# Small copies shared between two engines, and a new order around them, in a conditional mix with low-rank adapters

### What does this kernel compute?

```python
def reference(x, itok_B_0_15, itok_B_3_7, L0_cond_weights, L1_cond_A, L1_cond_B):
    # x: (64, 128, 2048) float32; both index lists: 64 integers
    # weights: (16, 128, 128); A: (8, 2048, 16); B: (8, 16, 2048)
    W = L0_cond_weights[itok_B_0_15]
    x = x + jnp.einsum('bct,bcd->bdt', x, W)
    B_sel = L1_cond_B[itok_B_3_7]
    A_sel = L1_cond_A[itok_B_3_7]
    Bx = jnp.einsum('bni,bri->bnr', x, B_sel)
    return x + jnp.einsum('bnr,bor->bno', Bx, A_sel) * 1.0
```

### Which lines change?

Of the sixteen quadrant copies of a lot, VectorE keeps the four of the first batch; ScalarE makes the other twelve, two behind each of six of its evictions (`spread_v`). Two semaphores stand in place of one. The up products of a batch come after the first quarter of the next batch, and those of a lot's last batch ahead of the next `down`. VectorE loads the adapter's register in each pick, directly behind an add, and no longer four at once ahead of the lot's first add. GpSimd picks the lot's W first and its four B behind them. At the start, the indices and the W of the first four batches are loaded through ScalarE's DMA queue in place of SyncE's, and all turns of half of A's terms come together, behind the third and the fourth batch.

```diff
-            def load_w(b):
-                which = sp.value_load(cond_sb[0:1, b:b + 1], min_val=0, max_val=S - 1)
-                sp.dma_start(w_first[b][:, :], mix_w[:, bass.ds(which, 1), :].rearrange("c s d -> c (s d)")
-                             ).then_inc(w_first_loaded[b], 16)
...
-            sp.dma_start(cond_sb[:, :], condition).then_inc(cond_loaded, 16)
             sp.dma_start(x_sb[0][:, :EARLY], x[0, :, :EARLY]).then_inc(x_loaded[0], 16)
-            sp.dma_start(adapter_sb[:, :], adapter).then_inc(adapter_loaded, 16)
-            sp.wait_ge(cond_loaded, 16)
-            load_w(0)
             sp.dma_start(x_sb[0][:, EARLY:], x[0, :, EARLY:]).then_inc(x_rest_loaded, 16)
+            load(1, 1)
             load_a(0)
-            load_w(1)
-            load(1, 1)
+            load(2, 2)
             load_a(1)
-            load_w(2)
-            load(2, 2)
-            load_w(3)
             load(3, 3)
             sp.dma_start(b_all[:, :], down_b.rearrange("p a k r -> p (a k r)")).then_inc(b_loaded, 16)
             sp.dma_start(w_all[:, :], mix_w.rearrange("c s d -> c (s d)")).then_inc(w_loaded, 16)
...
+            def lot_step(lot):
+
+                b = lot * LOT
+                select_w(b + 1, 1)
+                select_w(b + 2, 0)
+                select_w(b + 3, 1)
+                for t in range(LOT):
+                    select_b(b + t, t, lot)
...
-            for b in range(LOT, Y_SLOTS):
-                select_w(b, b % 2)
-                select_b(b, b % LOT, 1)
+            select_w(LOT, 0)
+            lot_step(1)
             with pool.Fori(1, BODIES) as i:
-                for k in range(Y_SLOTS):
-                    select_w(i * Y_SLOTS + k, k % 2)
-                    select_b(i * Y_SLOTS + k, k % LOT, i * 2 + k // LOT)
+                for half in range(2):
+                    select_w(i * Y_SLOTS + half * LOT, 0)
+                    lot_step(i * 2 + half)
...
-            def up(b, t):
-                pe.wait_ge(v_ready, b + 1)
+            def wait_for_v(lot, t):
+                if t == 0:
+                    pe.wait_ge(v_first_ready, lot + 1)
+                else:
+                    pe.wait_ge(v_other_ready, (LOT - 1) * lot + t)
+
+            def up(lot, t):
+                b = lot * LOT + t
+                wait_for_v(lot, t)
                 pe.wait_ge(a_ready, b + 1)
                 wait(pe, z_done, b)
...
-            def lot_step(lot, half, landed):
+            def lot_step(lot, half, landed, first=False):
+
 
                 before = half * LOT
                 for t in range(LOT):
                     b = lot * LOT + t
-                    for q in range(QUARTERS):
-                        mix(b, before + t, q, landed)
-                        if t == 0 and q == 0:
-                            down(lot - 1, 1 - half)
-                    up(b - LOT, t)
+                    mix(b, before + t, 0, landed)
+                    if t > 0:
+                        up(lot - 1, t - 1)
+                    else:
+                        if not first:
+                            up(lot - 2, LOT - 1)
+                        down(lot - 1, 1 - half)
+                    for q in range(1, QUARTERS):
+                        mix(b, before + t, q)
...
-            turn(0)
-            turn(1)
             for q in range(QUARTERS):
                 mix(2, 2, q, 16)
-            turn(2)
-            turn(3)
-            mix(3, 3, 0, 16)
-            mix(3, 3, 1)
-            turn(4)
-            turn(5)
-            mix(3, 3, 2)
-            mix(3, 3, 3)
-            turn(6)
-            turn(7)
+            for a in range(4):
+                turn(a)
+            for q in range(QUARTERS):
+                mix(3, 3, q, 16)
+            for a in range(4, ADAPTERS):
+                turn(a)
             pe.wait_ge(stacked_dve, ADAPTERS)
             pe.wait_ge(stacked_act, ADAPTERS)
-            lot_step(1, 1, 32)
+            lot_step(1, 1, 32, True)
             with pe.Fori(1, BODIES) as i:
                 for half in range(2):
                     lot_step(i * 2 + half, half, i * 32 + half * 16 + 16)
+            up(LOTS - 2, LOT - 1)
             down(LOTS - 1, 1)
             for t in range(LOT):
-                up_by_bank(WHOLE + t, t)
+                up_by_bank(LOTS - 1, t)
...
+            def spread_v(lot, t, half):
+
+                if (t, half) == (1, 0):
+                    act.wait_ge(v_step, STEPS * (lot + 1))
+                for quad in (2 * half, 2 * half + 1):
+                    terms = v_pair if quad < 3 else v_three
+                    last = nc.scalar.copy(v_terms[t][Q * quad:Q * (quad + 1), :], terms[Q * t:Q * (t + 1), :])
+                if half == 1:
+                    last.then_inc(v_other_ready, 1)
+
+            def lot_step(lot, half, stored=0):
+                b, k = lot * LOT, half * LOT
+                for t in range(LOT):
+                    for q in range(QUARTERS):
+                        keep(b + t, k + t, q, stored)
+                        if 2 <= t * QUARTERS + q < 2 * LOT:
+                            spread_v(lot - 1, (t * QUARTERS + q) // 2, q % 2)
+
+            def load_w(b):
+                which = act.value_load(cond_sb[0:1, b:b + 1], min_val=0, max_val=S - 1)
+                act.dma_start(w_first[b][:, :], mix_w[:, bass.ds(which, 1), :].rearrange("c s d -> c (s d)")
+                              ).then_inc(w_first_loaded[b], 16)
+
...
+            act.dma_start(cond_sb[:, :], condition).then_inc(cond_loaded, 16)
+            act.dma_start(adapter_sb[:, :], adapter).then_inc(adapter_loaded, 16)
             act.wait_ge(warm_set, 1)
             nc.scalar.copy(act_first[:, :], warm[:, 0:1])
-            keep(0, 0, 0)
-            keep(0, 0, 1)
+            act.wait_ge(cond_loaded, 16)
+            for b in range(LOT):
+                load_w(b)
+            for q in range(QUARTERS):
+                keep(0, 0, q)
             repeat_term(0, 1)
-            keep(0, 0, 2)
-            keep(0, 0, 3)
+            keep(1, 1, 0)
+            keep(1, 1, 1)
             repeat_term(0, 2)
+            keep(1, 1, 2)
+            keep(1, 1, 3)
+            keep(2, 2, 0)
+            keep(2, 2, 1)
+            repeat_term(1, 1)
+            keep(2, 2, 2)
+            keep(2, 2, 3)
+            repeat_term(1, 2)
+            for a in range(4):
+                stack(a)
             for q in range(QUARTERS):
-                keep(1, 1, q)
-            repeat_term(1, 1)
...
+                keep(3, 3, q)
+            for a in range(4, ADAPTERS):
+                stack(a)
             act.wait_ge(stacked_act, ADAPTERS)
-            for k in range(LOT, Y_SLOTS):
-                for q in range(QUARTERS):
-                    keep(k, k, q)
+            lot_step(1, 1)
             with act.Fori(1, BODIES) as i:
-                for k in range(Y_SLOTS):
-                    for q in range(QUARTERS):
-                        keep(i * Y_SLOTS + k, k, q, i * 16)
+                for half in range(2):
+                    lot_step(i * 2 + half, half, i * 16)
+            for t in range(1, LOT):
+                for half in range(2):
+                    spread_v(LOTS - 1, t, half)
...
-                for t in range(LOT):
-                    own = slice(Q * t, Q * (t + 1))
-                    for quad in range(LOT):
-                        terms = v_pair if quad < 3 else v_three
-                        last = nc.vector.tensor_copy(v_terms[t][Q * quad:Q * (quad + 1), :], terms[own, :])
-                    last.then_inc(v_ready, 1)
-
-            def adapter_of(b):
-                return dve.value_load(adapter_sb[0:1, bass.ds(b, 1)], min_val=0, max_val=ADAPTERS - 1)
-
-            def pick_a(which, s):
+                for quad in range(LOT):
+                    terms = v_pair if quad < 3 else v_three
+                    last = nc.vector.tensor_copy(v_terms[0][Q * quad:Q * (quad + 1), :], terms[0:Q, :])
+                last.then_inc(v_first_ready, 1)
+
+            def pick_a(b, s):
+                which = dve.value_load(adapter_sb[0:1, bass.ds(b, 1)], min_val=0, max_val=ADAPTERS - 1)
                 nc.vector.tensor_copy(a_sel[s][:, :], a_flat[:, bass.ds(which * T, T)]).then_inc(a_ready, 1)
...
-            def lot_step(lot, half):
-
-                b, k = lot * LOT, half * LOT
-                which = [adapter_of(b - LOT + t) for t in range(LOT)]
-                finish(b - LOT - 1, (k - LOT - 1) % Y_SLOTS)
-                lot_rest(b, k, lot - 1, which)
-
-            def lot_rest(b, k, lot, which):
-                pick_a(which[0], 0)
-                pick_a(which[1], 1)
-                split_v(lot)
-                finish(b - 4, (k - 4) % Y_SLOTS)
-                pick_a(which[2], 0)
-                finish(b - 3, (k - 3) % Y_SLOTS)
-                pick_a(which[3], 1)
-                finish(b - 2, (k - 2) % Y_SLOTS)
+            def lot_step(lot, half, first=False):
+
+                b, k = (lot - 1) * LOT, (1 - half) * LOT
```

(56 more changed lines are left out.)

### Where does the old version spend its time?

The page is one execution under the profiler, slowest core; times in us unless marked ns, Lnnn a source line. Parts: engine busy times, 40 slices in busy tenths (PEclk is TensorE's granted clock), DMA queues, the critical chain, the costliest instruction groups (busy, mean ns, idle before and its releaser), DMA issues.

```text
span 412.1 us, 13780 instructions
## 1 busy us (share of the span) xinstructions
PE 372.4 (90%) x5259; PEld 357.7 (87%) x5259; DVE 285.6 (69%) x497; ACT 162.6 (39%) x270; POOL 91.7 (22%) x205
## 2 busy tenths in 40 slices
PE   8698997999989999999989999999989999999923
PEld 5598997898989898998989998998979998999923
DVE  2733947767594957768495967769495966769695
ACT  3574442434244342534335342434334342434300
POOL 2540303113030313113040313113040313203000
PEclk9899999999999999999999999999999999999975
DMA  6993598898989999898989989898989989896558
GB/s 229 419 392 110 185 350 336 288 415 328 384 336 363 388 324 394 299 418 322 371 351 362 403 311 397 308 401 330 369 342 363 411 316 398 282 408 265 229 205 281
DMA packets 21477, 137.87 MB, mean 335 GB/s; under 512 B 2388, under 2 KB 2900, under 8 KB 5460
## 3 DMA queue, kind: packets, MB, share of 16 engines
q1 hardware_dynamic: 21460, 137.64, 87.2%
HBM read 70.52 MB, written 67.11 MB: 334 GB/s over the span
## 4 chain that ended last, share of the span: by engine, by line
DVE 33%; PE 32%; DVEq 16%; issue 13%; DMA 2%; POOL 1%; SPq 1%
PE y_ps L265 18%; DVEq L455 16%; DVE v_terms L451 14%; DVE y_all L462 9%; PE up_ps L284 8%; PE v_ps L277 4%; DVE a_sel L458 3%; DVE y_all L468 2%; DMA w_first<-in_mix_w 2%; PE up_ps L313 2%; DVE v_pair L440 1%; DVE v_three L445 1%; DVE v_one L437 1%; DVE v_two L443 1%; POOL y_all L226 0%
## 5 line engine op out<-in xcount | busy, mean ns | idle before, releaser
L265 PE MATMUL y_ps<-w_sel,x_sb 128*128 128x128 f32 x2048 | 248.7, 279 | 3.6 <-issue 2.5
L265 PEld LDWEIGHTS y_ps<-w_sel,x_sb 128*128 128x128 f32 x2048 | 236.8, 193 | 7.6 <-issue 6.3
L368 ACT COPY y_all<-y_ps 128x512 f32<-128x512 f32 x256 | 150.0, 586 | 223.0 <-PE y_ps L265 223.0
L462 DVE TENSOR_TENSOR y_all<-y_all,up_ps 128x2048 f32<-128x2048 f32 x60 | 137.3, 2288 | 89.8 <-issue 51.8
L284 PE MATMUL up_ps<-v_terms,a_sel 128*128 128x128 bf16 x1024 | 70.1, 223 | 25.5 <-DVE y_all L462 10.9
L215 POOL COPY b_sel<-b_all 128x256 f32 x128 | 54.4, 454 | 168.6 <-PE v_ps L277 150.1
L284 PEld LDWEIGHTS up_ps<-v_terms,a_sel 128*128 128x128 bf16 x1024 | 62.3, 100 | 31.1 <-issue 27.6
L277 PE MATMUL v_ps<-y_all,b_sel 128*32 128x128 f32 x2048 | 59.6, 273 | 2.5 <-issue 2.5
L277 PEld LDWEIGHTS v_ps<-y_all,b_sel 128*32 128x32 f32 x2048 | 55.0, 110 | 4.7 <-issue 2.8
L200 POOL TENSOR_TENSOR w_sel<-w_all,ident 128x128 f32<-128x128 f32 x60 | 27.6, 460 | 106.2 <-PE y_ps L265 100.9
L451 DVE COPY v_terms<-v_pair 32x128 bf16<-32x128 bf16 x192 | 47.2, 246 | 3.8
(11 more groups left out here) (26 smaller groups left out, 42.3 us busy)
## 6 DMA issues: line engine op xcount, KB each, us to landing
x_sb<-in_x SPq DMA_DIRECT2D x63, 1024.0 KB, 8.2
out_z<-y_all SPq DMA_DIRECT2D x60, 1024.0 KB, 7.0
out_z<-y_all SPq DMA_DIRECT2D x16, 256.0 KB, 2.9
a_all<-in_up_a SPq DMA_DIRECT2D x2, 512.0 KB, 6.1
b_all<-in_down_b SPq DMA_DIRECT2D x1, 1024.0 KB, 12.2
w_all<-in_mix_w SPq DMA_DIRECT2D x1, 1024.0 KB, 15.1
x_sb<-in_x SPq DMA_DIRECT2D x1, 768.0 KB, 4.1
w_first<-in_mix_w SPq DMA_DIRECT2D x4, 64.0 KB, 5.9
```

Source lines behind the costliest of these rows:

```text
L265: last = nc.tensor.matmul(y_ps[bank_of[n]][:, j * D:(j + 1) * D], x_sb[k % X_SLOTS][:, c * P:(c + 1) * P], w_sel[k % 2][:, :], start=True, ...
L368: nc.scalar.copy(y_sb[k][:, q * BANK:(q + 1) * BANK], y_ps[bank_of[k * QUARTERS + q]][:, :]).then_inc(y_kept, 1)
L462: nc.vector.tensor_tensor(y_sb[k], y_sb[k], up_ps[:, :], ALU.add).then_inc(z_done, 1)
```

### How fast was the old version?

| what | value |
|---|---|
| time, median of 3 runs | 413.1 us (412.89 to 413.33) |
| the profiled execution, its time and its span | 413.84 us, 412.1 us |
| TensorE busy, weight loads busy | 372.4 us (90%), 357.7 us (87%) |
| VectorE busy | 285.6 us (69%) |
| ScalarE busy | 162.6 us (39%) |
| GpSimd busy | 91.7 us (22%) |
| HBM read, written | 70.52 MB, 67.11 MB: 334 GB/s over the span |
| chain that ended last | DVE 33%, PE 32%, VectorE's queue at L455 16%, issue 13%, DMA 2% |
| `mix` L265, 2048 matmuls | 248.7 us, 279 ns each |
| `keep` L368, 256 copies of 128x512 on ScalarE | 150.0 us, 586 ns each |
| `finish` L462, 60 adds of 128x2048 on VectorE | 137.3 us, 2288 ns each |
| copies into `v_terms` L451 on VectorE, 192 and 64 | 47.2 us and 13.2 us, 246 ns and 207 ns each |
| `pick_a` L458, 64 copies of 128x2048 | 44.6 us, 718 ns each |

### What was predicted before the run?

TensorE was taken to bound the steady state, with the DMA close behind. From 413.1 us, 14 in the lots, 4 in the head and 3.5 in the tail were subtracted, giving 391.6; predicted 391.5 us, between 383 and 401.

### Faster or slower?

The kernel now needs 4.9% less time.

The changed kernel takes 393.37 us (392.64 to 394.14), the kernel before 413.22 us in the same runs: ratio 0.9514, 95% interval 0.9485 to 0.9544. Forecast were 391.5 us, between 383 and 401.

A forecast was written before the change was run, and what follows sets the result against it.

The forecast's parts named there:

- the lots: Steady state: a lot goes from 23.08 us to 22.1, about 14 us saved of 18.7 us of TensorE waits.
- the head: Start of the kernel: W over ScalarE's queue and the turns behind the third batch save about 4 us.
- the tail: End of the kernel: VectorE splits without twelve copies (2.8 us) and without late register loads, saving 3.5 us.
- The cause of the waits is VectorE's queue: four register loads: In the lots: loads from 80.18 to 85.84 us outlast the add they hide behind, delaying next add, picks and split.
- 0.3 us a lot was set aside for the DMA: In the lots: full DMA use is near 388 GB/s, so a lot was counted at 22.1 us, against TensorE's floor of 21.8.
- The 18.7 us of waits: TensorE in the 15 lots: 10.9 us for VectorE's adds and 7.8 for copies into v_terms, 1.25 us a lot.

### Why was the prediction right in time and wrong in its reason?

Times of a lot, the work on four batches, are from one `down` (the rank-16 products that VectorE splits and copies into v_terms) to the next, averaged over twelve lots. The three parts that the prediction named are the register loads moved behind the adds, twelve quadrant copies moved to ScalarE, and the up products a quarter later.

- **The time.** 391.5 us was forecast and 393.37 measured. What held: VectorE kept the lots back, TensorE was their next bound (21.8 us forecast, 21.88 measured) and the DMA had room (385 GB/s at a share of 0.99). But that the sum came out so near is luck: the lots gave 5.9 us more than forecast, the head 6.0 us less and the tail 1.4 us less.
- **The main cause: the add of a lot's first batch came late, behind sixteen copies that GpSimd's work made longer, and TensorE waited for it. The prediction left GpSimd out.** The diff also lets GpSimd pick the four W of a lot first and its four B behind them. In the old order its picks fall beside VectorE's split and quadrant copies, and make twelve of these copies 244 ns long instead of 202. With the three named parts all undone and GpSimd's new order kept, the kernel took 400.06 us; with GpSimd's order put back as well, 412.85 us. So the order is worth 12.8 us there, of 20 in all: a lot of 22.99 against 22.16 us, 0.83 us in each of 15 lots.
- **The rest of the lots' gain.** 0.28 us a lot lies between 22.16 and 21.88. With GpSimd's new order, copies on ScalarE as the only one of the three parts bring it (393.77 us, a lot of 21.91); up products a quarter later as the only one bring part (397.13 us, 22.05). The two cover the same wait, what is left of the one for that add, so undoing either in the changed kernel costs no time in the lots (21.88 and 21.91 us). The step from 23.37 to 22.99 us a lot is what is left of the reordering in the kernel without the three parts, the first pick of A made at the end of the lot before; it was not taken by itself.
- **The step that failed: "The cause of the waits is VectorE's queue: four register loads".** With the loads put back alone the kernel took 393.82 us; with the loads behind the adds as the only one of the three parts, 400.3 us, the same as without (400.06). The loads hold an add back there, by 2.94 us of idle VectorE, but `down` runs meanwhile, and the split needs `down`. In the kernel before they have the smaller part of the waits. One such lot of it, and TensorE's waits from 38 to 380 us:

```profile
202.02 3.70 PE L277 MATMUL v_ps<-y_all,b_sel 128*32 128x128 f32 x128
203.23 2.29 DVE L462 TENSOR_TENSOR y_all<-y_all,up_ps 128x2048 f32<-128x2048 f32 x1 [4.28 <-issue]
205.43 1.49 DVE L458 COPY a_sel<-a_stack 128x2048 bf16 x2
...
206.84 0.28 DVE L437 CAST v_one<-v_ps 128x128 bf16<-128x128 f32 x1
...
209.52 1.06 PE L284 MATMUL up_ps<-v_terms,a_sel 128*128 128x128 bf16 x16 [0.93 <-DVE v_terms L451]
```

```profile
PE up_ps L284 <- DVE y_all L462: 10.9, 15, 0.9
PE up_ps L284 <- DVE v_terms L451: 5.4, 6, 1.0
```

The loads hold the add back, two picks of A come behind it, and the split starts at 206.84 us, 1.1 us after the end of `down`; TensorE then waits for v_terms. That happens in six lots, 5.4 us in all, against 10.9 us for the adds. With the loads still four at once and only the first pick of A out of the way, in the kernel with GpSimd's old order and none of the three parts, these waits are down to 1.6 us.

- **The lots were mis-sized at 14 us; they gave 19.9.** The forecast took a lot of 23.08 us. That was the shorter of two that alternate: the mean of 15 was 351.11 / 15 = 23.4 us. And 0.3 us a lot was set aside for the DMA, which took none. The 18.7 us of waits that it started from count 2.4 us for v_terms that lie in the tail and stay.
- **The head was forecast 4 us shorter and became 2.0 us longer.** The forecast had W arrive sooner over ScalarE's queue. It landed 7.5 to 11.1 us after issue, before 2.5 to 8.1 us on SyncE's. SyncE no longer waited for the indices and had issued 3.5 MB of x and A when the first W was issued at 2.94 us. Mixing began at 11.16 us instead of 6.24. With W back on SyncE's queue and the rest of the change kept the kernel took 389.42 us, 4 us less than the changed kernel. How is open: in its one profile, of an execution of 393.1 us, mixing starts at 6.28 us, but the first `down` at 37.89, against 38.65 in the changed kernel and 36.67 before; the granted clock from 10 to 20 us was 0.66 there and 0.83 before. The faster executions left no trace, and the new places of the turns were not tried by themselves.
- **The tail** gave 2.1 us of 3.5: with the twelve copies back on VectorE it was 24.3 us long again, so the copies are all of it; the register loads gave nothing there.
- **Left open:** whether GpSimd's order matters as much once the twelve copies are off VectorE. The copies on ScalarE with GpSimd's old order were not tried; the twelve took 3.4 us there and TensorE's wait for the add was 0.94 us, so moving the copies alone may well have been enough (an estimate). Nor were the register loads moved alone in the kernel before, where the first pick of A also stood ahead of the split.

The Trainium skill, in GPSIMD Engine Reference, Specifications, says that GpSimd shares its SBUF interfaces with VectorE and contends with instructions in a two-port performance mode or with two SBUF inputs. The runs agree: v_three, with two inputs from SBUF, took 353 ns with GpSimd's old order and 292 with the new one, and the bf16 copies 244 and 202, while v_one and v_pair, which read PSUM, stayed (289 and 291, 338 and 339). Whether the copies run in such a mode no run shows.

### What carries over to other kernels?

When a wait names VectorE, look at what GpSimd does in the same microseconds before counting VectorE's own instructions: on the page before, a mean of 246 ns for a copy that takes 184 in the changed kernel was the sign. Here it paid to put GpSimd's picks where VectorE was not copying. Where a diff has several parts, undo one at a time and also keep one at a time: undoing a single one of the three named parts cost nothing in the lots, because other parts covered the same wait.

### What did the runs show of the hardware?

- Small bf16 copies of 32x128 took 184 ns each on VectorE where GpSimd was still, and 295 on ScalarE. Three of them took 0.58 us on VectorE where they met no GpSimd instruction, and 0.76 to 0.98 us beside one (in one lot with GpSimd's old order and one with its new).
- A small load on another engine's queue was not spared the large ones: 64 KB issued at 2.94 us on ScalarE's queue, with 3.5 MB issued on SyncE's, landed 7.5 us later, with 273 GB/s moving in the first 10 us. It did land before half of A, issued at 2.22 us and there at 12.0. This is how the Trainium skill has it in DMA: Bandwidth & Descriptors, Issuing engines are not separate DMA queues: transfers from different engines run on the same 16 DMA engines and interleave, and a second issuing engine saves only the time to issue.
- A register load on VectorE's queue took 0.3 to 1.5 us (median 1.19 before, 0.99 after).
